# ScalarE's rounding of the next context moved behind the copy of o in a perceiver layer

### What does this kernel compute?

```python
def _L0_xattn_ref(Q, K, V, WQ, WK, WV, WO, bO):      # Q = layernorm(x), K = V = ctx_1024
    q = (Q @ WQ).reshape(N, ql, HEADS, DK)
    k = (K @ WK).reshape(N, kl, HEADS, DK)
    v = (V @ WV).reshape(N, kl, HEADS, DV)
    compat = jnp.einsum('nqhk,nlhk->nhql', q, k) / math.sqrt(DK)
    weights = jax.nn.softmax(compat, axis=3)
    attn = jnp.einsum('nhqk,nkhv->nqhv', weights, v).reshape(N, ql, HEADS * DV)
    return attn @ WO + bO
...
x = x + _L0_xattn_ref(_layernorm(x, axis=-1), ctx_1024, ctx_1024, ...)
x = x + _L0_attn_ref(_layernorm(x, axis=-1), ...)
x = x + _L0_ffn_ref(_layernorm(x, axis=-1), ...)
```

### What was edited?

`split_hi_last` stood at the end of the first group of each context but the first (groups 4, 8, ..., 28). It now stands in the second group of the context (5, 9, ..., 29), behind `ot_copy` and the exponentials 5 and 6 of the group before. Waits, operands and all other orders are as they were.

```diff
@@ -579,6 +579,8 @@
                 if g:
                     exps(g - 1, 5)
                     exps(g - 1, 6)
+                    if g > 1 and g % NU == 1:
+                        split_hi_last(g // NU)
                 for b, n in units[1:]:
                     ct_split_hi(b, n)
                 max_copy(g)
@@ -590,8 +592,6 @@
                 if g == 0:
                     q_copy(6)
                 exps(g, 4)
-                if g and g % NU == 0:
-                    split_hi_last(g // NU)
 
             for g in range(NG):
                 group(g)
```

### What does the profiler show before the change?

How to read it: one execution, slowest core, us unless ns; L and a number is a source line. 1 busy time by engine, 2 the same in 40 slices (tenths; PEclk the granted TensorE clock), 3 DMA queues, 4 the chain that set the end, 5 groups by cost and what they waited for, 6 DMA issues and landing times.

```text
span 852.9 us, 17878 instructions
## 1 busy us (share of the span) xinstructions
PE 821.1 (96%) x7322; PEld 798.4 (94%) x7322; DVE 609.9 (72%) x1088; ACT 381.2 (45%) x774; POOL 531.6 (62%) x456
## 2 busy tenths in 40 slices
PE   6999999999999999999999999999999999999788
PEld 6899999999999999999999999999999999888778
DVE  5877776777677767776777677767776765778875
ACT  5554444444444444444444444444444334546542
POOL 4375669656856696569566966696668999340000
PEclk9999999999999999999999999999999999999999
DMA  8200002000200020002000100011100013310000
GB/s 281 78 1 2 1 2 78 2 1 2 78 2 2 1 78 2 2 1 78 1 2 1 46 34 2 1 31 49 55 28 2 1 39 111 122 41 1 2 1 25
DMA packets 14769, 27.37 MB, mean 32 GB/s; under 512 B 2776, under 2 KB 12768, under 8 KB 13664
## 3 DMA queue, kind: packets, MB, share of 16 engines
q1 hardware_dynamic: 14400, 25.97, 9.0%
q10 hardware_dynamic: 288, 0.26, 0.1%
HBM read 25.71 MB, written 0.52 MB: 31 GB/s over the span
## 4 chain that ended last, share of the span: by engine, by line
PE 74%; POOL 9%; DVE 7%; ACT 6%; issue 2%; DMA 0%; SPq 0%; ACTq 0%; POOLq 0%; DVEq 0%
PE ps L1050 29%; PE ps L1099 28%; PE ps L996 6%; POOL pr L414 4%; PE ps L1031 3%; ACT pr L533 2%; PE ps L1084 2%; PE ps L1042 2%; DVE heads L914 2%; ACT pf L534 1%; ACT ctxs L542 1%; POOL headsP L444 1%; PE ps L1072 1%; POOL ctxs L409 1%; DVE m L755 1%
## 5 line engine op out<-in xcount | busy, mean ns | idle before, releaser
L414 POOL TENSOR_TENSOR pr<-pf,pr 128x512 fp32r<-128x512 f32 (+1 forms) x224 | 266.6, 1222 | 141.7 <-ACT pf L534 141.0
L1099 PE MATMUL ps<-pr,ctxs 128*128 128x256 f32 (+1 forms) x2496 | 321.7, 285 | 0.6 <-POOL pr L414 0.6
L1099 PEld LDWEIGHTS ps<-pr,ctxs 128*128 128x128 f32 (+1 forms) x2496 | 305.9, 191 | 2.7 <-POOL pr L414 1.0
L1050 PE MATMUL ps<-qp,ctxA 128*128 128x256 f32 x1536 | 209.1, 287 | 0.0
L755 DVE TENSOR_TENSOR m<-ps,m 128x256 f32<-128x256 f32 (+1 forms) x384 | 162.5, 423 | 58.5 <-PE ps L1050 46.7
L1050 PEld LDWEIGHTS ps<-qp,ctxA 128*128 128x128 f32 x1536 | 190.9, 190 | 2.2
L779 DVE TENSOR_TENSOR pf<-ps,mb 128x512 f32<-128x512 f32 (+1 forms) x224 | 129.6, 644 | 53.8 <-ACT mb L525 52.6
L533 ACT ACTIVATE pr<-pf 128x512 fp32r<-128x512 f32 (+1 forms) x224 | 132.9, 593 | 68.9 <-PE ps L1099 68.2
L525 ACT ACTIVATE mb<-ps 128x256 f32<-128x256 f32 x32 | 12.3, 385 | 272.5 <-PE ps L1065 272.5
L534 ACT ACTIVATE pf<-pf 128x512 f32<-128x512 f32 (+1 forms) x224 | 132.1, 590 | 0.0
L1050 PE MATMUL ps<-qp,ctxB 128*128 128x256 f32 (+1 forms) x960 | 119.4, 281 | 0.7
(11 more groups left out here) (107 smaller groups left out, 839.1 us busy)
## 6 DMA issues: line engine op xcount, KB each, us to landing
raw<-in_ctx_dram SPq DMA_DIRECT2D x8, 1536.0 KB
WKs<-in_L_xattn_WK_dram SPq DMA_DIRECT2D x4, 256.0 KB, 7.3
WQs<-in_L_xattn_WQ_dram SPq DMA_DIRECT2D x4, 256.0 KB, 7.2
WVs<-in_L_xattn_WV_dram SPq DMA_DIRECT2D x1, 1024.0 KB, 10.6
WOs<-in_L_xattn_WO_dram SPq DMA_DIRECT2D x1, 1024.0 KB, 5.6
nat<-in_L_attn_q_w_dram SPq DMA_DIRECT2D x1, 1024.0 KB, 5.8
nat<-in_L_attn_k_w_dram SPq DMA_DIRECT2D x1, 1024.0 KB, 9.8
nat<-in_L_attn_v_w_dram SPq DMA_DIRECT2D x1, 1024.0 KB, 12.1
```

The lines of the kernel that those rows point to most:

```text
L414: pool.tensor_tensor(pair(pr[:, 1, :, :], i), pair(pf, i), pair(pr[:, 0, :, :], i).bitcast(F32), ALU.subtract).then_inc(lo_done, 1)
L1050: ins = pe.matmul(ps[0:keys(j), j // 2, (j % 2) * QW:(j % 2 + 1) * QW], ctxT(b, c, j)[:, k, :], qp[:, qp_slot(g), a, k, :], start=(r == 0) ...
L1099: ins = pe.matmul(ps[:, OB, k * QW:(k + 1) * QW], ctxs[0:r, j, c, k * P:(k + 1) * P], pr[0:r, a, j, :], start=(j == 0 and a + c == 0), sto ...
```

### What were the times without the change?

| what | before |
|---|---|
| time, median of 3 runs | 854.98 us (854.82 to 856.58) |
| the profiled execution's own time | 854.68 us |
| its span | 852.9 us |
| TensorE matmul (PE) busy | 821.1 us, 96% |
| VectorE (DVE) busy | 609.9 us, 72% |
| GpSimd (POOL) busy | 531.6 us, 62% |
| ScalarE (ACT) busy | 381.2 us, 45% |
| mean granted clock of TensorE | 0.998 of full speed |
| matmuls of the values, L1099 | 2496, 321.7 us |
| matmuls of the scores, L1050 | 1536 and 960, 209.1 and 119.4 us |

### What did the forecast say?

TensorE, busy 96% of the span at the full 2.4 GHz, was taken to bound the kernel. Six waits, 5.9 us, perhaps 6.4 with the matmul pipeline's restart, off 854.98 gave 848.9 us, range 847.3 to 851.0.

### Faster or slower?

The edit hardly moved the run time (-0.47%).

| what | before | after |
|---|---|---|
| time, median | 854.9 us (854.28 to 856.58, 6 runs) | 851.15 us (848.75 to 852.58, 6 runs) |
| the profiled execution's own time | 854.68 us | 848.75 us |
| its span | 852.9 us | 846.9 us |
| PE, DVE, ACT, POOL busy | 821.1, 609.9, 381.2, 531.6 us | 819.8, 614.1, 380.4, 530.0 us |

The ratio is 0.9953, with a 95% interval of 0.9935 to 0.9971: faster by 0.47%. The profiled execution of the changed kernel is the shortest of its six; the median lies 2.4 us above it.

What follows compares the result with a forecast made beforehand.

Steps and rivals of the forecast that it cites:

- the copy of o no longer stands behind the rounding: In the context at 126 us, the copy starts at about 125.69, ends near 126.3, and TensorE's wait of about 1.0 us goes.
- Nobody waits for the moved rounding: In the second context, the rounding ends near 129.5 us; GpSimd wants it only at 133.65, after its own earlier work.
- VectorE caught up there as was said: VectorE idles about half a microsecond before each pair of maxima and catches up.
- The gain per context: TensorE's waits for the copy of o before 640 us: six waits go, 5.9 us in all.
- perhaps 6.4: The six waits' gain in us if the restart of the matmul pipeline is counted too, instead of 5.9.
- the last context: The seventh wait's gain is probably lost: GpSimd works gaplessly from 643.01, so TensorE 1.1 us earlier waits 1.1 us longer.
- The prediction's 6.1 us: The whole forecast gain: six waits, 5.9 us, perhaps 6.4 with the pipeline restart, taking 854.98 to 848.9 us.

### Why was the prediction right, and where two of its steps missed?

The prediction said faster, 848.9 us with a range of 847.3 to 851.0. The first measurement gave a median of 851.15 us, 0.15 us over that range, but a ratio of 0.9953, which off the 854.98 us that the prediction started from is 850.96 us; a second measurement of the same kernel gave 850.02 us. The direction is right, and the gain lies at the small end of what was said. That the time came so near is in part luck, as the sum below shows.

**The main cause: the copy of o no longer stands behind the rounding.** Before, ScalarE rounded a context for 1.68 us and only then copied o, and TensorE's product with WV waited for the copy seven times, 7.1 us in all. After, that wait is at nought. With the rounding placed right behind the copy, but still ahead of the exponentials, the kernel took 850.66 us against 850.02 us for the full change, so it is the order against the copy that brings the gain. This step held.

**Nobody waits for the moved rounding.** This held too: in the second context it ended at 129.66 us and GpSimd wanted it at 133.84. VectorE caught up there as was said, and its fourth shift waited 0.79 us for GpSimd's sum without any wait of TensorE behind it.

**The gain per context was taken too small.** The prediction took six waits of 0.98 us, 5.9 us, "perhaps 6.4". In the trace the scores of group 30, in the last context, start at 660.49 us instead of 668.83, 8.34 us or seven times 1.19 us earlier. With six contexts changed and the last left alone the kernel took 847.27 us against 854.55 us, 7.28 us less. The wait that the profile gives is less than what the stop costs. In the second context the sums stood 2.21 us ahead of the next scores with the wait and 0.83 us without it: 1.38 us apart, where the wait itself was 1.15 us. Over all seven contexts this distance fell by 1.03 to 1.38 us, 8.59 us in all (the changed kernel's first sums came 0.17 us later, hence the 8.34). The distance between two stretches of the same work, one blocked and one free, was already in the trace of before and is the better term.

**The step that failed: the last context.** The prediction said that its gain would be lost to GpSimd's unbroken run of work there, at whose end TensorE waits for low parts, and it put down no loss besides. In the changed kernel that run made TensorE wait for nothing: it became 0.94 us shorter (636.03 to 713.04 us, against 643.01 to 720.96), and both waits for low parts, 0.57 us, went away. Before the change it was longer because VectorE's four adds of the bias had run into its last low part of group 29, which took 2.04 us. But TensorE also came to the last values 2.19 us later in that run than before (710.97 less 636.03, against 715.76 less 643.01), since it had been stopped on the way. So whether GpSimd alone would have taken back the last gain is not shown. What took it back, and more, was VectorE's work. In the changed kernel its adds begin 6.18 us after the start of GpSimd's seven low parts (671.62 against 665.44), not 7.54 us (679.95 against 672.41): 1.36 us earlier in GpSimd's work, with a large low part and the small one still to come, where before only the small one was left. Now VectorE was held: 5.35 us for four adds instead of 1.42. The maximum over keys stands behind them, and TensorE waited 3.33 us for it. No term of the sum held this. The change in the last context alone made the kernel slower, 856.85 us against 854.55 us (ratio 1.0025, 1.0012 to 1.0037), and leaving the last context alone was 2.75 us faster than the full change.

So the sum that the profiled execution shows is 8.34 us gained, 3.33 us lost again and 0.57 us of low-part waits saved, 5.58 us, of the 5.93 us between the two executions (854.68 to 848.75). The prediction's 6.1 us came near it by luck, because a gain that was too small and a loss that was missing met.

**That the adds are held, not slow, is shown.** With each cut from 256 columns to one, a single one still took up to 2.00 us, the four 3.42 us, and TensorE still waited 1.4 us: 1.93 us less of adds, 1.93 us less of waiting. The Trainium skill, page "SBUF — State Buffer", section "SBUF: two separate sides", says that a VectorE operation with two SBUF inputs and a GpSimd operation that reads SBUF take one shared pair of ports as an exclusive lock for the whole instruction, and that the other fully blocks. The traces agree in the main: VectorE's adds and GpSimd's low parts and sums both read two SBUF tensors, one add of 0.41 us stretched to 2.17 us, and a one-column add of 0.145 us to 2.00 us. VectorE's maxima, which read one input from PSUM and one from SBUF, ran beside the same GpSimd work at a mean of 423 ns both before and after. Each held add of the changed kernel ended 0.27 to 0.29 us after a GpSimd operation did. Where GpSimd had long finished, twelve VectorE operations of the same size, 128 x 256 with both inputs in SBUF, took 415 to 426 ns, none more:

```profile
L974 DVE TENSOR_TENSOR hTp<-hf,hTp x12: 415/416/426, 821.7 to 842.6; 128x256 fp32r<-128x256 f32 x12
```

What decides in a burst which engine is held is open. Of four later adds of the same shape in the same trace, one took 2.77 us beside GpSimd's conversion of integers (4.09 us), while another, recorded at 740.84 us inside such a conversion (737.54 to 741.63), took 0.43 us, where that rule would have had it wait. And before the change, with the adds cut to one column, VectorE was held as well, 1.94 us for one add.

**The rest of the median.** The profiled execution took 848.75 us and the median 851.15. The runs with a mean granted clock of 0.996 took 850.35 and 850.42 us, those with 0.994 took 851.89 to 852.58. The traces show where part of it lies. Four of them have the wait of 3.3 us: two of the changed kernel, one with the rounding right behind the copy, and one with the last context alone changed. In three, all at 0.996, the granted clock was at its lower level of 1.2 GHz for part of the time around the wait (means of 0.83 to 0.93 in the stretch of 10 us that holds it), and the 54 matmuls of the values right behind it took 8.19 to 8.21 us. In the fourth, at 0.998, it stayed at 2.4 GHz and they took 6.72 us. Where TensorE did not stop, before the change and with the last context left alone, the same stretch shows the full clock. So the new wait costs its 3.3 us always, and the clock some 1.5 us more in three traces of four. For the runs at 0.994 there is no profile, and what makes the fall come or not is open.

### What carries over to other kernels?

An engine's queue should hold the result that the busiest engine wants next ahead of work with several microseconds of slack; here that is worth 1.2 us each time. When such a change moves the busiest engine against the others, look on the stretch it moves through for rare work that stands in a queue ahead of something urgent, and ask what each piece will now run beside: one set of four small adds took back 3.3 of 8.3 us. Where a change repeats, time it in all places but one and in that one alone, as the places need not be worth the same.

### What did the runs show of the hardware that was not expected?

- On VectorE four adds of 128 x 256 with both inputs in SBUF took 0.41 us each where GpSimd's small low part gave way to them (2.04 us instead of 0.72), and up to 2.17 us each when they came 1.36 us earlier in GpSimd's work. With the adds whole, which engine pays turned with that shift: all four traces with the last context changed show the same minimum and median, 411 and 1498 ns, and both with the old order there show at most 415 ns.
- The hold does not shrink with the held operation: an add of one column took up to 2.00 us, and 0.145 us when free.
- An idle time of 3.3 us on TensorE went with a lowered granted clock (0.83 to 0.93 over the 10 us around it) in three traces and with the full clock in a fourth, of the same kernel as one of the three.
